# Gates of a gated recurrence: normalised with VectorE's reciprocal, or as sigmoids of a difference of logarithms on ScalarE

## The diff under test

The division leaves VectorE. ScalarE takes the sigmoids f and i of all four units of a group into `log`, then turns them into logarithms in place with two instructions of 128 x 2048 elements a group (`logarithms`; a constant of 1e-37 is added so that no logarithm of zero is taken). VectorE subtracts (`difference`), and ScalarE takes two sigmoids of the difference, one with the sign turned (`gates`). So a group's scans happen while the next group's units are projected, and `outputs(g)` stand one group later: behind the second unit of group g + 2, and those of group 2 behind the last projection. `log` and `val` now hold two groups, the gates have three buffers, `sig` (for g only) two.

```diff
-                    if u % J == 1 and u > J:
-                        outputs(u // J - 1)
+                    if u % J == 1 and u > 2 * J:
+                        outputs(u // J - 2)
+                outputs(G - 2)
...
+                def logarithms(g):
+                    act.wait_ge(k.r_sig.sem, k.r_sig.at(J * (g + 1)))
+                    for h in range(2):
+                        part = log[g % 2][:, :, h * J // 2:(h + 1) * J // 2, :]
+                        act.activation(part, part, ACT.Ln, bias=tiny[:, 0:1]).then_inc(k.r_logged.sem, 1)
+
+                def gates(u):
+                    g, j = divmod(u, J)
+                    act.wait_ge(k.r_diff.sem, k.r_diff.at(u + 1))
+                    act.wait_ge(k.r_scan.sem, k.r_scan.at(u - 2))
+                    act.activation(gate[u % 3][:, 1, :], log[g % 2][:, 0, j, :], ACT.Sigmoid, scale=-1.0)
+                    act.activation(gate[u % 3][:, 0, :], log[g % 2][:, 0, j, :], ACT.Sigmoid).then_inc(k.r_gates.sem, 1)
+
+                for g in range(G):
+                    for j in range(J):
+                        sigmoids(g * J + j)
+                        if g > 0:
+                            gates((g - 1) * J + j)
+                    logarithms(g)
+                for j in range(J):
+                    gates((G - 1) * J + j)
...
-                    dve.tensor_scalar(gate[p][:, 0, :], sf, TINY, None, ALU.max).then_inc(k.r_floor.sem, 1)
-                    dve.tensor_tensor(val[p][:, :], val[p][:, :], sig[p][:, 0, :], ALU.max)
-                    dve.wait_ge(k.r_floor.sem, k.r_floor.at(u + 1))
-                    dve.scalar_tensor_tensor(gate[p][:, 1, :], si, TINY, gate[p][:, 0, :], ALU.max, ALU.add).then_inc(k.r_sum.sem, 1)
-                    dve.wait_ge(k.r_sum.sem, k.r_sum.at(u + 1))
-                    dve.reciprocal(inv[p][:, :], gate[p][:, 1, :]).then_inc(k.r_inv.sem, 1)
-                    dve.wait_ge(k.r_inv.sem, k.r_inv.at(u + 1))
-                    dve.scalar_tensor_tensor(gate[p][:, 1, :], si, TINY, inv[p][:, :], ALU.max, ALU.mult)
-                    dve.tensor_tensor(gate[p][:, 0, :], gate[p][:, 0, :], inv[p][:, :], ALU.mult).then_inc(k.r_gates.sem, 1)
+                    dve.tensor_tensor(v, v, sig[u % 2][:, :], ALU.max).then_inc(k.r_top.sem, 1)
+
+                def difference(u):
+                    g, j = divmod(u, J)
+                    lf, li = log[g % 2][:, 0, j, :], log[g % 2][:, 1, j, :]
+                    dve.wait_ge(k.r_logged.sem, k.r_logged.at(2 * g + 2 * j // J + 1))
+                    dve.tensor_tensor(lf, lf, li, ALU.subtract).then_inc(k.r_diff.sem, 1)
...
-                for u in range(G * J):
-                    gates(u)
-                    scan(u)
-                    if u % J == 2 and u > J:
-                        add(u // J - 1)
+                for g in range(G):
+                    for j in range(J):
+                        top(g * J + j)
+                        if g > 0:
+                            scan((g - 1) * J + j)
+                    if g > 1:
+                        add(g - 2)
+                    for j in range(J):
+                        difference(g * J + j)
+                for j in range(J):
+                    if j == J // 2:
+                        add(G - 2)
+                    scan((G - 1) * J + j)
                 add(G - 1)
```

More of the change, by code:

```diff
@@ L730, in recurrence @@
     nc, ps = k.nc, k.ps
-    N = 2
     with ExitStack() as ctx:
@@ L736, in recurrence @@
         g_init = k.sb("g_init", [P, 2, J], ctx=ctx)
[L737 to L740, removed]
+        tiny = k.sb("r_tiny", [P, 1], ctx=ctx)
+        log = [k.sb(f"log{p}", [P, 2, J, TG], ctx=ctx) for p in range(2)]
+        val = [k.sb(f"val{p}", [P, J, TG], ctx=ctx) for p in range(2)]
+        sig = [k.sb(f"sig{p}", [P, TG], ctx=ctx) for p in range(2)]
+        gate = [k.sb(f"gate{p}", [P, 2, TG], ctx=ctx) for p in range(3)]
         hid = [k.sb(f"hid{p}", [P, J, TG], ctx=ctx) for p in range(2)]
@@ L785, in _, with sigmoids @@
                 act.wait_ge(k.r_init.sem, 2)
-                for u in range(G * J):
-                    j, p = u % J, u % N
+                def sigmoids(u):
+                    g, j = divmod(u, J)
+                    p = g % 2
                     act.wait_ge(k.r_proj.sem, k.r_proj.at(u + 1))
-                    if u >= N:
-                        act.wait_ge(k.r_scan.sem, k.r_scan.at(u - N + 1))
+                    act.wait_ge(k.r_scan.sem, k.r_scan.at(u - 2 * J + 1))
+                    act.wait_ge(k.r_top.sem, k.r_top.at(u - 1))
@@ L791, in _ @@
                     for part in (1, 2, 0):
-                        act.activation(sig[p][:, part, :], ps[:, 3 * (u % 2) + part, :], ACT.Sigmoid, scale=1 / (WS * NS), bias=bias1[:, 0, part * J + j:part * J + j + 1])
-                    act.activation(val[p][:, :], ps[:, 3 * (u % 2), :], ACT.Identity, scale=1 / (WS * NS), bias=bias_half[:, j:j + 1]).then_inc(k.r_sig.sem, 1)
+                        to = sig[u % 2][:, :] if part == 0 else log[p][:, part - 1, j, :]
+                        act.activation(to, ps[:, 3 * (u % 2) + part, :], ACT.Sigmoid, scale=1 / (WS * NS), bias=bias1[:, 0, part * J + j:part * J + j + 1])
@@ new lines, in sigmoids @@
+                    act.activation(val[p][:, j, :], ps[:, 3 * (u % 2), :], ACT.Identity, scale=1 / (WS * NS), bias=bias_half[:, j:j + 1]).then_inc(k.r_sig.sem, 1)
+                def logarithms(g):
[9 more added lines that the diff above has]
+                    act.activation(gate[u % 3][:, 0, :], log[g % 2][:, 0, j, :], ACT.Sigmoid).then_inc(k.r_gates.sem, 1)
@@ L795, in _ @@
+                for g in range(G):
[6 more added lines that the diff above has]
+                    gates((G - 1) * J + j)
             @block.vector
             def _(dve):
+                dve.memset(tiny[:, :], TINY)
                 dve.tensor_scalar(bias_half[:, :], bias1[:, 0, 0:J], 0.5, None, ALU.add).then_inc(k.r_init.sem, 1)
@@ L799, in _, with top @@
                 dve.scalar_tensor_tensor(g_init[:, 1, :], init[:, 0, :], 0.5, g_init[:, 0, :], ALU.add, ALU.max).then_inc(k.r_init.sem, 1)
[L801 to L803 removed]
+                def top(u):
+                    g, j = divmod(u, J)
+                    v = val[g % 2][:, j, :]
                     dve.wait_ge(k.r_sig.sem, k.r_sig.at(u + 1))
[L805 to L813 removed]
@@ L815, in scan @@
+                    dve.tensor_tensor(v, v, sig[u % 2][:, :], ALU.max).then_inc(k.r_top.sem, 1)
+                def difference(u):
+                    g, j = divmod(u, J)
+                    lf, li = log[g % 2][:, 0, j, :], log[g % 2][:, 1, j, :]
+                    dve.wait_ge(k.r_logged.sem, k.r_logged.at(2 * g + 2 * j // J + 1))
+                    dve.tensor_tensor(lf, lf, li, ALU.subtract).then_inc(k.r_diff.sem, 1)
                 def scan(u):
                     g, j = divmod(u, J)
-                    p = u % N
+                    v, a = val[g % 2][:, j, :], gate[u % 3]
@@ L818, in scan @@
                     dve.wait_ge(k.r_gates.sem, k.r_gates.at(u + 1))
-                    dve.tensor_tensor(val[p][:, :], val[p][:, :], gate[p][:, 1, :], ALU.mult).then_inc(k.r_valued.sem, 1)
+                    dve.wait_ge(k.r_top.sem, k.r_top.at(u + 1))
+                    dve.tensor_tensor(v, v, a[:, 1, :], ALU.mult).then_inc(k.r_valued.sem, 1)
                     dve.wait_ge(k.r_valued.sem, k.r_valued.at(u + 1))
-                    first_val, first_coef = val[p][:, 0:TG:S], gate[p][:, 0, 0:TG:S]
+                    first_val, first_coef = v[:, 0:TG:S], a[:, 0, 0:TG:S]
@@ L828, in scan @@
                         dve.wait_ge(k.r_out.sem, k.r_out.at(g - 1))
-                    dve.tensor_tensor_scan(hid[g % 2][:, j, :], gate[p][:, 0, :], val[p][:, :], 0.0, ALU.mult, ALU.add).then_inc(k.r_scan.sem, 1)
+                    dve.tensor_tensor_scan(hid[g % 2][:, j, :], a[:, 0, :], v, 0.0, ALU.mult, ALU.add).then_inc(k.r_scan.sem, 1)
                 def add(g):
@@ L2229, in build @@
         k.r_added = k.count("r_added", 1)
-        k.r_scan = k.count("r_scan", 2)
+        k.r_scan = k.count("r_scan", 8)
         k.r_out = k.count("r_out", 1)
@@ L2234, in build @@
         k.r_sig = k.count("r_sig", 2)
-        k.r_floor = k.count("r_floor")
-        k.r_sum = k.count("r_sum")
-        k.r_inv = k.count("r_inv")
+        k.r_top = k.count("r_top", 2)
+        k.r_logged = k.count("r_logged")
+        k.r_diff = k.count("r_diff")
         k.r_gates = k.count("r_gates")
```

1 line of the change is left out of this document (removed).

## What the kernel has to compute

```python
proj = x @ W1 + b1
hidden, forget_gate, input_gate = jnp.split(proj, 3, axis=-1)
diff = jax.nn.softplus(-forget_gate) - jax.nn.softplus(-input_gate)
log_coeffs = -jax.nn.softplus(diff)
log_val_coeffs = -jax.nn.softplus(-diff)
log_values = log_val_coeffs + log_g(hidden)
...
log_h = a_star + jax.lax.cumlogsumexp(log_values - a_star, axis=1)
out = jnp.exp(log_h[:, -S:]) @ W2 + b2
```

## Where the time went without the edit

| | |
|---|---|
| median of 3 runs | 1565.94 us (1562.79 to 1566.61) |
| the profiled execution's own time | 1566.47 us |
| its span in the trace | 1564.6 us |
| busy share of the span: PE, DVE, ACT, POOL | 77%, 70%, 50%, 29% |
| the recurrence stage in the trace | from 406.6 to 564.6 us |

### Profiler output for the unedited kernel

One profiled execution on the slowest core, in us unless ns is written; L12 is line 12 of the kernel. 1 busy time (PEld: TensorE's weight loads), 2 busy tenths in 40 slices (PEclk: granted clock), 3 DMA queues, 4 the chain that ended last, 5 costly groups with the idle time before them and its releaser, 6 DMA issues. The chain is left out here.

```text
span 1564.6 us, 40990 instructions
## 1 busy us (share of the span) xinstructions
PE 1200.6 (77%) x13450; PEld 872.8 (56%) x13450; DVE 1102.2 (70%) x2985; ACT 781.1 (50%) x2076; POOL 447.2 (29%) x480
## 2 busy tenths in 40 slices
PE   4899999997667542999999974876895065999950
PEld 2688888885334331998888853432464033666630
DVE  5799999996799988795555536433657886666646
ACT  6688888885423231784444430521455115665530
POOL 0555555550200000002333320020020017477740
PEclk9999999998888865999999995877996559999985
DMA  2433333321000039201111117579203502233328
GB/s 93 100 80 81 81 81 78 78 70 59 1 0 1 0 101 359 91 2 33 51 51 49 49 32 241 176 226 349 80 1 108 233 20 75 62 106 103 103 72 268
DMA packets 111807, 150.27 MB, mean 96 GB/s; under 512 B 13625, under 2 KB 96962, under 8 KB 111682
## 3 DMA queue, kind: packets, MB, share of 16 engines
q1 hardware_dynamic: 95730, 112.80, 23.1%
q0 software_dynamic: 11328, 30.95, 6.4%
q10 hardware_dynamic: 4624, 4.85, 1.0%
HBM read 126.80 MB, written 21.76 MB: 95 GB/s over the span
## 5 line engine op out<-in xcount | busy, mean ns | idle before, releaser
L1231 ACT ACTIVATE mixture_and_attentions_h<-ps,mixture_and_attentions_b 128x128 f32<-128x128 f32 x440 | 125.3, 373 | 126.5 <-PE ps L1183 125.2
L1183 PE MATMUL ps<-xture_and_attentions_m_w 128*128 128x128 f16 x1872 | 155.9, 219 | 1.7 <-DVE xture_and_attentions_m_w L1261 1.7
L1183 PEld LDWEIGHTS ps<-xture_and_attentions_m_w 128*128 x1872 | 129.1, 98 | 36.5 <-issue 2.6
L1505 POOL DMA_INDIRECT tage_second_mixture_rows<-n_rows,e_second_mixture_r_token x79 | 88.2, 1116 | 140.1 <-SPq L1336 116.3
L1269 DVE TENSOR_SCALAR ixture_and_attentions_hs<-mixture_and_attentions_h 128x512 f16<-128x512 f32 x110 | 47.2, 429 | 112.7 <-PE ps L1202 97.8
L1300 POOL DMA_INDIRECT ture_and_attentions_rows<-n_rows,e_and_attentions_r_token x39 | 38.7, 992 | 307.1 <-SPq L1138 208.8
L641 POOL TENSOR_TENSOR ads_and_recurrence_ctx_s<-ads_and_recurrence_ctx_c,ads_and_recurrence_ctx_s 128x512 f16<-128x512 f32 x64 | 74.2, 1160 | 177.4 <-ACT ads_and_recurrence_ctx_s L570 177.4
L590 ACT ACTIVATE ads_and_recurrence_probs<-ps,s_and_recurrence_neg_max 128x257 f32<-128x257 f32 x256 | 117.7, 480 | 1.1 <-DVE s_and_recurrence_neg_max L672 1.1
L1201 PE MATMUL ps<-xture_and_attentions_m_w,ixture_and_attentions_hs 128*128 x312 | 117.5, 379 | 0.2 <-DVE xture_and_attentions_m_w L1280 0.2
L1386 PE MATMUL ps<-stage_second_mixture_m_w,stage_second_mixture_x_s 128*128 x474 | 91.5, 330 | 2.0 <-issue 1.9
L1509 POOL DMA_INDIRECT y_rows<-stage_second_mixture_y,ge_second_mixture_r_dest x79 | 77.4, 980 | 41.9 <-DVE stage_second_mixture_y L1486 21.8
(11 more groups left out here) (391 smaller groups left out, 3376.8 us busy)
## 6 DMA issues: line engine op xcount, KB each, us to landing
ads_and_recurrence_ctx_t<-in_ctx_t SPq DMA_DIRECT2D x64, 257.0 KB, 2.7
e_and_attentions_b_ctx_t<-in_ctx_t SPq DMA_DIRECT2D x14, 1028.0 KB, 9.1
ure_and_attentions_b_ctx<-in_ctx SPq DMA_DIRECT2D x28, 512.0 KB, 8.2
xture_and_attentions_m_w<-in_m_w SPq DMA_DIRECT2D x2, 5632.0 KB, 37.4
ds_and_recurrence_mask_i<-in_mask SPq DMA_DIRECT2D x256, 32.1 KB, 1.7
stage_second_mixture_c_y<-y_rows SPq DMA_DIRECT2D x16, 512.0 KB, 5.0
stage_second_mixture_m_w<-in_m_w SPq DMA_DIRECT2D x2, 3840.0 KB, 20.5
xture_and_attentions_m_w<-in_m_w SPq DMA_DIRECT2D x1, 5120.0 KB, 16.6
```

The costliest lines, as they stand in the source:

```text
L1183: last = pe.matmul(ps[:, UB + 2 * (u % 2) + f // PER, (f % PER) * P:(f % PER + 1) * P], slots.of(e, c, at, P), a[:, c, :], start=(n == 0), ...
L1231: last = act.activation(h32[n][:, at:at + P], ps[:, UB + 2 * (u % 2) + n, at:at + P], ACT.Silu, scale=1 / (WS * NS), bias=b1[:, bass.ds(e ...
L1505: pool.indirect_dma_start(rows[s % R][:, :], None, k.n_rows, bass.IndirectOffsetOnAxis(ap=r.token[:, s:s + 1], axis=0)).then_inc(k.t_rows[ ...
```

## Forecast, written ahead of the run

VectorE was taken to bound the stage, 8.72 us a unit, with TensorE the bound after the change. The path's terms sum to 111.1 us in place of 157.9, so 1566.5 - 46.8 = 1519.7 us, range 1514 to 1529.

## Timing with the edit

New time over old: 0.9695, so faster.

| | before | changed |
|---|---|---|
| median of 4 runs each | 1564.37 us | 1517.76 us |
| lowest to highest | 1562.49 to 1566.61 | 1511.55 to 1519.53 |
| span of the profiled execution | 1564.6 | 1517.7 |
| recurrence stage in it | 157.9 | 112.1 |

The ratio is 0.9695, with a 95% interval of 0.9671 to 0.9719: faster by 3%. The forecast was 1519.7 us. In this and what follows a **stage** runs from the start of the first table load on ScalarE to the end of the last add on VectorE (406.62 to 564.56 before, 404.91 to 517.00 after). It is read from the trace and not from the total, for a reason that the last experiment shows: the rest of the kernel, in which nothing changed, moves by some us from run to run.

A forecast was written before the change was run, and what follows sets the result against it.

The forecast's parts named there:

- entry to the first sigmoid: Stage start, from the first matmul to ScalarE's first sigmoid: 6.8 us, as before, with a slow first projection.
- group 0: First four units, paced by TensorE: three projections of 3.88 us, then 2.43 and 0.13, together 14.2 us.
- three switches: ScalarE's load, two logarithms, load, behind groups 0, 1 and 2: 6.52 us each, 19.6 us on the path.
- group 1: Units 4 to 7: TensorE waits about 4 us ahead of unit 6, whose projection restarts slow; 15.8 us.
- groups 2 and 3: Outputs fill the switch and TensorE never stops: 22.4 us less 6.5, 15.9 each, 31.8 us.
- tail: From group 2's last gates: scan of unit 11, the adds, outputs(2) with a slow restart, outputs(3), handovers: 22.95 us.
- TensorE becomes the bound, ScalarE a close second: From group 2 on, a group takes TensorE 22.4 us against ScalarE's 20.3.
- Rival 2: Each switch empties ScalarE, some 1.4 us more for each of eight loads: +8.7 us, 1528 us; chance 0.11.
- rival 1: TensorE's clock falls at every wait, slowing unit 6, outputs(2) and outputs(3): +4.6 us, 1524 us; chance 0.13.
- third restart: Slow TensorE restart at outputs(3), behind a wait of 1.8 us: 2.7 us more, within the clock rival's +4.6.
- 2.2 us less if the clock never fell: With no slow TensorE restarts the sum would be 2.2 us lower, 1517.5 us.
- Rivals 3 and 4: TensorE stays at 1.2 GHz, +32.6 us, 1599 us (0.02); engines hand over in series, no gain, about 1566 us (0.02).

The follow-up runs named there:

- experiment 8: Changed kernel with 16 idle matmuls behind unit 5 and adds of groups 0 and 1 one scan earlier: stage 108.3 against 112.1 us, median 1519.97 against 1518.71.
- 1: Kernel before the change, in its own order, with the reciprocal left out: stage 120.0 us, 1526.55 us in all (0.9754).
- 4: Changed kernel with an unused 128x512 reciprocal put back on VectorE behind each maximum: stage 133.2 us, 1541.74 us in all (0.9851).
- 2: Changed kernel with the logarithms replaced by sigmoids, so the eight table loads between groups go: stage 105.9 us, 1514.83 us in all (0.9679).
- 3: Changed kernel with one more table load ahead of and behind each pair of logarithms, eight more: stage 117.8 us, 1525.18 us in all (0.9745).
- 7: Changed kernel with the outputs of groups 0 and 1 cut to a quarter of their matmuls: stage 109.2 us, 1512.82 us in all (0.9669).
- 6: Changed kernel with 16 idle matmuls on TensorE behind the projection of unit 5: stage 107.7 us, 1514.18 us in all (0.9678).
- 5: Kernel before the change without the reciprocal, outputs two units later in TensorE's queue and adds behind them: stage 110.6 us, 1514.99 us in all (0.9683).

## Looking back

### Why the prediction was right, point by point

The sum's terms, each as forecast and as read from the changed kernel's trace:

| term | forecast | measured |
|---|---|---|
| entry to the first sigmoid | 6.8 | 6.5 |
| group 0 | 14.2 | 14.05 |
| three switches | 19.6 | 19.5 |
| group 1 | 15.8 | 16.9 |
| groups 2 and 3 | 31.8 | 31.9 |
| tail | 22.95 | 23.3 |
| together | 111.1 | 112.1 |

- *VectorE was the bound and the reciprocal most of the gain.* Shown both ways: out of the old kernel it gives 37.9 us (1), put into the new one it costs 21.1 (4).
- *TensorE becomes the bound, ScalarE a close second.* Shown: a group of 22.45 us, unmoved without loads (2), 23.02 with twice the loads (3), 20.25 with shorter outputs (7).
- *A table load costs 1.28 us.* Shown (3): no gap of over 0.03 us stands ahead of a load between groups or behind it. Rival 2 needed such gaps, and it falls. The Trainium skill, ScalarE: Activation LUTs, section What ACT_TABLE_LOAD costs, adds about 1.38 us of draining to each load. The trace doesn't agree, as it has no such gap; by that rule the forecast would have been some 8 us higher.
- *The restart of TensorE.* The mechanism was right (granted clock 0.56 at unit 6, 1.00 with the dummies of 6), the size too small: I took the one row of a projection behind 3.86 us of idle, 1.7 us lost, and it was 2.9. The outputs of group 2 lost 2.15 (9.22 us against 7.07 at full speed) in place of 1.8. These two are the whole of the missing 1 us and more; the entry and the gates (1.04 us a pair, 1.12 taken) gave some back. So rival 1 was right on unit 6 (1.0 us more than in the sum, 1.1 measured) and on 0.35 of the 0.9 us for outputs(2). Its third restart, at the last outputs behind a wait of 1.5 us, didn't come: 7.17 us for 32 records. With a wait of 2.79 us it did come there (3). The prediction's 2.2 us less if the clock never fell is too low: its two losses of 1.8 make 3.6, and unit 6 alone gave 2.9 (6).
- *Rivals 3 and 4.* The granted clock was 0.92 in the stage, and the engines overlapped: neither occurred.
- *The total.* That it came so near the forecast of 1519.7 is in part luck. The stage gained 1.0 us less than forecast. But in the profiled execution (1519.53 us) the part ahead of it was 1.7 us shorter than in the kernel before (404.91 against 406.62) and the part behind it 0.7 longer, and the median of the four runs lies another 1.8 lower, at 1517.76. The change doesn't touch these parts; over the eleven traces the stage begins between 404.7 and 406.9 us, and for the part behind it see experiment 8.

What the prediction didn't ask is how the 46 us divide. It used the later outputs (they fill the switches) without a price for them. The reciprocal left out of the old order gives 37.9 us, and with the outputs two units later 9.4 more (1, 5). Left open: whether the edits of experiment 8 make the kernel faster in total.

### What to carry to other kernels

When an engine with no idle time loses work, the gain ends at the next engine's own time for a period, so add up every engine's work by period, not over the stage, and then look at what waits in its queue: an instruction that waits for a late result holds up all that is queued behind it. A slow operation may be worth two table loads, if they are paid once for a group of tiles, as here, and stand where another engine has work queued: from the first outputs to those of group 2 they cost nothing (2). A gain of a few us in one stage is better read from that stage in the trace than from the total.

### What was not expected of the hardware

How slowly TensorE restarts isn't told by the length of the idle time alone: behind 2.99 us one restart was slow and the next was not, in one execution (7); behind 3.69 us a projection took 6.8 us, behind 6.27 us 5.6 (3), and the outputs of group 2 behind 7.43 us took 8.6 to 9.7 us in five kernels. What decides it, no run here shows.
